# A support product in two bf16 parts, and eight of eleven symmetric sums done by accumulating DMAs

## The chip, the cores and the metric

The kernel runs on one core of one Trainium2 chip. The metric is the device time of one execution in microseconds (us); the median of three runs is used. The core has TensorE (matmuls, "PE" in the profile), VectorE ("DVE"), ScalarE ("ACT"), GpSimd ("POOL"), SyncE ("SP", which only issues DMAs here) and 16 DMA engines that all queues share.

## What is computed

The reference passes a matrix x (1354 x 512) through four graph layers with the same adjacency matrix adj (1354 x 1354), each followed by a residual and a layer norm. The change touches the first layer (L0) and the preparation of the second (L1):

```python
# L0: quantised support, then the product with adj
x  = act_quant(input, act_alpha, 4)              # levels 0..15 after scaling (negative x: below 0, not clipped)
support = relu(matmul(x / act_delta, weight_q / wgt_delta) * act_delta * wgt_delta)   # weight levels -7..7
support_q = act_quant(support, act_alpha2, 4)
output = matmul(adj / s, support_q / support_delta) * s * support_delta
x = layernorm(x + output)
# L1: the symmetric matrix of the second layer
adj_n = adjacent_mat((A + A.T) * 0.5)            # adds the identity, then dinv[:,None] * adj * dinv[None,:]
y = Coefficient2 @ adj_n @ x                     # Coefficient2 and A are adj
x = layernorm(x + y)
# L2: eight-head graph attention and an MLP; L3: masked attention. Not touched by the change.
```

## The kernel before

Nodes are padded to 1408 = 11 tiles of 128 (T = 11). Each engine has its own instruction list, written by hand in the order in which it runs; semaphores tie them together, and an instruction that waits holds everything behind it on its engine. There is no scheduler: the order is the code's.

The stage that the change touches ends at 132 us. Its work is:

- **Loads.** SyncE issues, in order: the weight, x transposed (four pieces of 128 features, `xT3`), parts of the L3 weights, adj transposed in four groups (`at_raw`, the 11 tiles in fp32, which lie in the buffer `r_s`), then the natural tiles of adj (`nat(t)`, L383) into four buffers in turn (`nat_buf`, two in `r_st` and two in `r_xs`). Tiles 0 to 3 are loaded at once; tile t + 4 waits for `s_lo`, the last use of buffer t % 4. Between them stand the load of x (4 and 7 tiles) and, behind `nat(7)`, two loads of 1 MB each (`wq_n`, `wk_n`, L403), so `nat(8)` stands behind these in the queue.
- **Levels of x.** VectorE scales and rounds each piece (`x_levels`, L871), ScalarE takes the rounding constant off again (L536); the pieces stay fp32.
- **Support product.** TensorE multiplies them with the weight levels, fp32 times fp32, tile by tile (L1440 to L1448), 4 matmuls a tile, into four PSUM banks. ScalarE applies relu (`sup_relu`), VectorE rounds (`quantise`) and thereby frees the bank.
- **Scale of adj.** The largest absolute row sum of adj transposed sets a power-of-two scale. ScalarE makes the sums of tiles 4 to 8 (`abs_row`), VectorE those of the other six (`abs_sum`). GpSimd takes the maximum over partitions; then `sig_ready` lets the splitting begin.
- **Splitting adj transposed.** For each tile, ScalarE writes the fp16 high part (L565) and VectorE the low part (L948); eight of the `quantise` calls stand between these on VectorE.
- **Quantised product.** TensorE: first four output tiles together, as the parts arrive (L1456), then tiles 4 to 10 one by one (L1465). Output tile t from 8 on needs `aq_read(t-7)`, that is, VectorE's `ln0_stats(t-8)`.
- **Symmetric sums.** For tile t, adj's natural tile + the transposed tile + twice the identity. For t < DMA_SUMS = 4, VectorE adds the identity to the transposed tile (L953) and GpSimd issues a DMA that adds this tile to the natural one in SBUF (L504). For the other seven, VectorE does both additions (`symmetric`, L970). Then ScalarE writes the high part and the row sums (`sym_hi`), VectorE the low part (`sym_lo`), over the place of the transposed tile.
- **End of the stage.** VectorE alternates `sym_lo` and `ln0_stats`, then makes the degrees (`degrees`, L984, ending in `deg_ready`), the last three `ln0_stats`, `ln0_scale`, and the fp16 parts of x (`x1_lo`, L1033). TensorE fills in products of L3's weights ("folds", L1483 to L1502); the last of them (L1496, L1500) waits for ScalarE's `fold_out(3)`, which itself stands behind `deg_ready`. Then TensorE begins the product of the symmetric matrix with x (L1475).

## Time and profile before

| | |
|---|---|
| Median of three runs (lowest, highest) | 953.07 us (952.36, 953.78) |
| The profiled execution's own time | 953.97 us |
| Its span, first to last instruction | 952.2 us |
| Mean granted TensorE clock over the span | 0.986 of full |
| Busy over the span | PE 908.9 us (95%), DVE 701.1 (74%), ACT 445.5 (47%), POOL 40.3 (4%) |
| DMA, mean of the whole span | 85 GB/s; issued from SyncE (q1) 61.00 MB, from GpSimd (q0) 19.52 MB |

The table is read as follows. The span is what the trace covers; the execution's own time is 1.8 us more. TensorE is busy nearly throughout, but busy shares are averages over stages: in the first 132 us VectorE, ScalarE and the DMA engines are much busier than their share of the whole says, and what a change there is worth depends on which of them hands over last to the next stage.

### The profile page before, as it was taken

The numbers are of one execution on the slowest core, as the hardware profiler recorded it, in microseconds if no ns is written. First come the engines' busy times: TensorE is split into PE (matmuls) and PEld (weight loads), VectorE is DVE, ScalarE is ACT, GpSimd is POOL, SyncE is SP. The second block draws the span as 40 slices with busy tenths as digits, with TensorE's granted clock in tenths as the row PEclk, the third lists the DMA queues.
The fourth block names the chain that finished last, engine by engine and source line by source line (L and its number), as shares of the span: only waits on it lengthen the run. The fifth ranks groups of instructions, "written<-read, shape, count | busy, mean of one in ns | idle before, by whom it ended". The sixth has DMA issues, their size and how long they took to land.

```text
span 952.2 us, 16151 instructions
## 1 busy us (share of the span) xinstructions
PE 908.9 (95%) x6129; PEld 613.8 (64%) x6129; DVE 701.1 (74%) x1399; ACT 445.5 (47%) x445; POOL 40.3 (4%) x52
## 2 busy tenths in 40 slices
PE   5999999999999999999999999998998999999994
PEld 2444454444445589999999999994545655655541
DVE  5797975217655798898898998976795566776774
ACT  4672450011111398898988988975322212112110
POOL 0010000000000000000000100100000000000000
PEclk9999979999999999999999999999999999999997
DMA  9879110005111054445434432220000011121110
GB/s 356 352 166 344 35 62 28 0 1 184 65 60 57 8 128 105 115 118 174 82 95 110 87 87 58 58 73 15 1 0 2 30 41 42 45 75 40 47 46 17
DMA packets 23228, 81.14 MB, mean 85 GB/s; under 512 B 2611, under 2 KB 4019, under 8 KB 23182
## 3 DMA queue, kind: packets, MB, share of 16 engines
q1 hardware_dynamic: 19150, 61.00, 17.8%
q0 software_dynamic: 4032, 19.52, 10.5%
q8 instruction: 30, 0.49, 0.2%
q14 instruction: 16, 0.13, 0.0%
...
## 4 chain that ended last, share of the span: by engine, by line
PE 42%; DVE 9%; issue 4%; ACT 3%; DVEq 0%; ACTq 0%
PE ps L1527 18%; PE ps L1627 12%; PE ps L1644 7%; PE ps L1775 1%; PE ps L1674 1%; DVE bns L962 1%; PE ps L1697 1%; DVE r_y L1319 1%; DVE r_x L967 1%; ACT r_st L683 1%; DVE rv L859 1%; DVE r_at L1371 1%; DVE pre L1312 1%; DVE amax L1273 0%; ACT r_s L717 0%
## 5 line engine op out<-in xcount | busy, mean ns | idle before, releaser
L1627 PE MATMUL ps<-r_s,r_st 128*128 (+2 forms) x1760 | 198.2, 269 | 0.0
L1627 PEld LDWEIGHTS ps<-r_s,r_st 128*128 128x128 f32 (+1 forms) x1760 | 195.1, 187 | 0.5
L1222 DVE CUSTOM_DVE_ANT_0 r_at<-r_at,r_s 128x1354 f32<-128x1354 f32 x88 | 137.8, 1566 | 3.1
L683 ACT ACTIVATE r_st<-ps 128x1408 f32<-128x1408 f32 x80 | 106.5, 1331 | 8.1 <-PE ps L1644 8.1
L1527 PE MATMUL ps<-r_y,r_s 128*128 (+3 forms) x924 | 107.1, 277 | 0.8 <-DVE r_s L1341 0.8
L1219 DVE SCALAR_TENSOR_TENSOR r_at<-r_at,es_pair 128x1354 f32<-128x1354 f32 x64 | 103.9, 1623 | 1.9 <-ACT r_at L660 0.9
L1527 PEld LDWEIGHTS ps<-r_y,r_s 128*128 128x128 f16 x924 | 69.0, 98 | 38.1 <-DVE r_s L1341 1.0
L1527 PE MATMUL ps<-r_at 128*128 128x512 f16 x363 | 82.5, 387 | 3.1 <-DVE r_at L1371 3.1
L1475 PE MATMUL ps<-r_xs,r_s 128*128 128x512 f16 x363 | 81.4, 388 | 0.0
L1475 PE MATMUL ps<-r_y,r_at 128*128 128x512 f16 x363 | 80.0, 379 | 0.0
L827 ACT ACTIVATE r_s<-r_s,nmax,k 128x1354 f32<-128x1354 f32 x11 | 16.7, 1517 | 119.3 <-DVE nmax L1366 119.3
L717 ACT ACTIVATE r_at<-r_at,nmax 128x1354 f32<-128x1354 f32 x44 | 62.5, 1422 | 12.6 <-DVE nmax L1222 12.4
L717 ACT ACTIVATE r_s<-r_at,nmax 128x1354 f32<-128x1354 f32 x44 | 62.5, 1422 | 11.3 <-DVE nmax L1222 10.1
L1527 PEld LDWEIGHTS ps<-r_at 128*128 128x128 f16 x363 | 35.7, 99 | 45.5 <-DVE r_at L1371 3.3
L1475 PEld LDWEIGHTS ps<-r_xs,r_s 128*128 (+1 forms) x363 | 36.1, 100 | 44.8 <-issue 2.8
L1644 PE MATMUL ps<-ident,r_s 128*128 128x128 f32 x484 | 60.5, 273 | 3.2 <-ACT r_s L717 3.2
L1475 PEld LDWEIGHTS ps<-r_y,r_at 128*128 (+1 forms) x363 | 35.6, 98 | 41.5
L1644 PE MATMUL ps<-ident,r_at 128*128 128x128 f32 x484 | 60.3, 273 | 0.6 <-ACT r_at L717 0.6
L1644 PEld LDWEIGHTS ps<-ident,r_s 128*128 128x128 f32 x484 | 54.1, 145 | 3.8 <-ACT r_s L717 3.8
L1644 PEld LDWEIGHTS ps<-ident,r_at 128*128 128x128 f32 x484 | 54.1, 145 | 1.1 <-issue 1.1
L1042 DVE SCALAR_TENSOR_TENSOR r_y<-ps,ycol,r_y 128x512 f16<-128x512 f32 x11 | 8.3, 751 | 51.4 <-ACT r_y L626 51.4
L640 ACT ACTIVATE r_xs<-ps 128x512 f16<-128x512 f32 x11 | 6.6, 597 | 75.1 <-PE ps L1552 75.1
...
## 6 DMA issues: line engine op xcount, KB each, us to landing
r_at<-r_at POOLq DMA_DIRECT2D x24, 677.0 KB, 5.3
r_st<-in_adj_dram SPq DMA_DIRECT2D x22, 677.0 KB, 4.0
r_at<-e_dst_rows SPq DMA_DIRECT2D x7, 1354.0 KB, 5.9
...
r_st<-in_adj_dram SPq DMA_DIRECT2D x6, 704.0 KB, 9.7
r_xs<-in_adj_dram SPq DMA_DIRECT2D x5, 704.0 KB, 11.5
r_y<-in_xT_dram SPq DMA_DIRECT2D x4, 704.0 KB, 11.4
...
```

The costliest lines, as they stand in the source:

```text
L683: nc.scalar.activation(PT[:, s % 2, :], src, ACT.Copy).then_inc(pt_ready, 1)
L717: nc.scalar.activation(PR[s % 2][:, 0:N], src, ACT.Exp, scale=-1.0, bias=top).then_inc(p_ready, 1)
L827: nc.scalar.activation(S3[:, b, 0:N], S3[:, b, 0:N], ACT.Exp, scale=kc(KAPPA), bias=nmax[:, b:b + 1], accum_out=rs3[:, b:b + 1]).then_inc( ...
L859: ch(v.scalar_tensor_tensor(out=h, in0=y, scalar=val, in1=y, op0=ALU.mult, op1=ALU.mult))
L962: ch(v.bn_stats(bns[:], pre[:, b, :]))
L967: return v.tensor_scalar(r_x[:, t, :] if dst is None else dst, pre[:, b, :], mv[:, 0:1], rv[:, 2:3], ALU.subtract, ALU.mult)
L1219: ch(v.scalar_tensor_tensor(out=dst, in0=drow[:, hh, 0, :], scalar=es_pair[:, s:s + 1], in1=drow[:, hh, 1, :], op0=ALU.add, op1=ALU.max))
L1222: v.tensor_tensor_reduce(out=dst, in0=dst, in1=mask[:, t, :], scale=-1.0, scalar=BIG, op0=ALU.add, op1=ALU.min, accum_out=top).then_inc(g_ ...
L1475: last = mm(out_bank, left(a, j), right[:, bb, j, :], start=(j == 0 and part == 0), stop=(j == T - 1 and part == 2))
L1527: last = mm(out, left(a, k), right(bb, k), start=(k == ks[0] and n == 0), stop=(k == ks[-1] and n == 2))
L1627: last = mm(ps[0:w, bank, c0:c0 + HW], PT[:, s % 2, j * P:j * P + w], Wh[:, j, bass.ts(h, 1), :].rearrange("p h d -> p (h d)"), start=(j = ...
L1644: last = tr(ps[:, 3 * (s % 2) + j // KD, bass.ts(j % KD, P)], PR[s % 2][:, bass.ts(j, P)], ident[:])
```

## The change

1. ScalarE writes the rounded levels of x as bf16 (`x_parts[0]`), and VectorE writes what bf16 lost as a second bf16 part (`x_low_part`, four new VectorE instructions). They lie in `r_at[:, 0, 3:11]`, the place of the fp16 high parts of tiles 3 to 10. The weight levels are written as bf16 (`w_lev`).
2. The support product takes both parts, bf16 times bf16: 88 matmuls. The first four tiles are walked by piece of x instead of by tile.
3. `abs_row` on ScalarE now covers tiles 0 to 6 and 9, and VectorE's `abs_sum` tiles 7, 8 and 10. Four of the first six `quantise` calls stand ahead of the maximum, two behind it; the other five stand in the first three steps of the splitting. ScalarE's splitting of tile 3 waits for the whole support product.
4. DMA_SUMS is 8: four more identity additions in the splitting on VectorE, four more accumulating DMAs on GpSimd, and only tiles 8, 9 and 10 are summed by VectorE.

The core of the diff:

```diff
-        DMA_SUMS = 4
+        DMA_SUMS = 8
-        ASUM_ACT = range(4, 9)
+        ASUM_DVE = (7, 8, 10)
             for t in range(DMA_SUMS):
-                pool.wait_ge(ld_nat[t], 16)
+                pool.wait_ge(ld_nat[t % 4], 16 * (t // 4 + 1))
                 pool.wait_ge(at_diag, t + 1)
-                nc.gpsimd.dma_start(nat_buf[t], at_raw[:, t, :], accum_op=ALU.add).then_inc(sym_landed[t], 16)
+                nc.gpsimd.dma_start(nat_buf[t % 4], at_raw[:, t, :], accum_op=ALU.add).then_inc(sym_landed[t % 4], 16)
...
-                nc.scalar.activation(xT3[:, k, :], xT3[:, k, :], ACT.Copy, bias=-ROUND).then_inc(xq_ready, 1)
+                nc.scalar.activation(x_parts[:, 0, k, :], xT3[:, k, :], ACT.Copy, bias=-ROUND).then_inc(xq_ready, 1)
...
             for t in range(T):
+                if t == X_ROW:
+                    act.wait_ge(sup_done, T)
                 nc.scalar.activation(r_at[:, 0, t, :], at_raw[:, t, :], ACT.Copy, scale=c(SIG)).then_inc(at_hi, 1)
-                if t + 3 < T:
-                    sup_relu(t + 3)
+                for u in range(2 * t + 6, min(2 * t + 8, T)):
+                    sup_relu(u)
...
+            def x_low_part(k):
+                dve.wait_ge(xq_ready, k + 1)
+                v.scalar_tensor_tensor(out=x_parts[:, 1, k, :], in0=xT3[:, k, :], scalar=ROUND, in1=x_parts[:, 0, k, :],
+                                       op0=ALU.subtract, op1=ALU.subtract).then_inc(x_low, 1)
...
             ch(v.tensor_scalar(wlev, wlev, c(NMEAN), c(RSTD), ALU.add, ALU.mult))
+            x_low_part(0)
...
-            for k in range(2, KD):
-                x_levels(k)
+            x_levels(2)
+            x_low_part(1)
+            x_levels(3)
+            x_low_part(2)
+            x_low_part(3)
...
             v.tensor_reduce(amax[:, 4:5], asum[:], AX_X, ALU.max).then_inc(amax_in, 1)
+            quantise(4)
+            quantise(5)
             dve.wait_ge(amax_out, 1)
...
-                        pe.wait_ge(xq_ready, k + 1)
-                    last = mm(ps[:, b, :], xT3[:, k, bass.ts(t, P)], wk3[:, k, :], start=(k == 0), stop=(k == KD - 1))
+            for t in range(4, T):
+                pe.wait_ge(q_ready, t - 3)
+                for k in range(KD):
+                    for part in range(2):
+                        last = mm(ps[:, SUP_BANK[t % 4], :], x_parts[:, part, k, bass.ts(t, P)], w_lev[:, k, :],
+                                  start=(k == 0 and part == 0), stop=(k == KD - 1 and part == 1))
```

ScalarE, before, from the second-last step of the levels of x (L536) to the first split tile (L565); L551 is `abs_row`, L546 is `sup_relu`:

```order
L536 ACTIVATE r_y<-r_y 128x1408 x2
L551 ACTIVATE r_at,asum<-r_s 128x1408 x2
L546 ACTIVATE pre<-ps,cs 128x512
L551 ACTIVATE r_at,asum<-r_s 128x1408
L546 ACTIVATE pre<-ps,cs 128x512
L551 ACTIVATE r_at,asum<-r_s 128x1408 x2
L546 ACTIVATE pre<-ps,cs 128x512
L565 ACTIVATE r_at<-r_s,cs 128x1408
```

The same place now; L541 are the levels, L556 is `abs_row`, L551 is `sup_relu`, L576 the first split tile:

```order
L541 ACTIVATE r_at<-r_y 128x1408 x2
L556 ACTIVATE r_at,asum<-r_s 128x1408 x4
L551 ACTIVATE pre<-ps,cs 128x512 x2
L556 ACTIVATE r_at,asum<-r_s 128x1408
L551 ACTIVATE pre<-ps,cs 128x512
L556 ACTIVATE r_at,asum<-r_s 128x1408
L551 ACTIVATE pre<-ps,cs 128x512
L556 ACTIVATE r_at,asum<-r_s 128x1408
L551 ACTIVATE pre<-ps,cs 128x512
L556 ACTIVATE r_at,asum<-r_s 128x1408
L551 ACTIVATE pre<-ps,cs 128x512
L576 ACTIVATE r_at<-r_s,cs 128x1408
```

Three `abs_row` and three `sup_relu` more stand ahead of the first split tile on ScalarE.

VectorE, before, from the last low parts of adj transposed (L948) through the symmetric stage; L981 is `sym_lo`, L973 and L975 are `symmetric`, L994 begins `ln0_stats`:

```order
L948 SCALAR_TENSOR_TENSOR r_at<-r_s,cs,r_at 128x1408 x2
L981 SCALAR_TENSOR_TENSOR r_s<-r_st,cs,r_s 128x1408 x2
L981 SCALAR_TENSOR_TENSOR r_s<-r_xs,cs,r_s 128x1408
L973 TENSOR_TENSOR r_st<-r_st,r_s 128x1408
L975 TENSOR_TENSOR r_st<-r_st,ident 128x128
L981 SCALAR_TENSOR_TENSOR r_s<-r_xs,cs,r_s 128x1408
L973 TENSOR_TENSOR r_st<-r_st,r_s 128x1408
L975 TENSOR_TENSOR r_st<-r_st,ident 128x128
L981 SCALAR_TENSOR_TENSOR r_s<-r_st,cs,r_s 128x1408
L973 TENSOR_TENSOR r_xs<-r_xs,r_s 128x1408
L975 TENSOR_TENSOR r_xs<-r_xs,ident 128x128
L981 SCALAR_TENSOR_TENSOR r_s<-r_st,cs,r_s 128x1408
```

The same stage now; L1004 is `sym_lo`, L1017 begins `ln0_stats`:

```order
L1004 SCALAR_TENSOR_TENSOR r_s<-r_st,cs,r_s 128x1408 x2
L1004 SCALAR_TENSOR_TENSOR r_s<-r_xs,cs,r_s 128x1408 x2
L1004 SCALAR_TENSOR_TENSOR r_s<-r_st,cs,r_s 128x1408 x2
L1017 SCALAR_TENSOR_TENSOR r_x<-ps,cs,r_x 128x512
L1020 BN_STATS bns<-r_x 128x6
```

The three `symmetric` pairs of this stretch are gone from VectorE (a fourth, behind the first four `ln0_stats`, too); the six `sym_lo` stand in a row, each behind a DMA of GpSimd that must have landed and behind ScalarE's `sym_hi`.

## Rows read from the trace of the kernel before

**Rows 1.** Windows, 0 to 132 us: length, engine busy (x), PEclk, DMA share, GB/s.

```profile
0.00:132.00 132.00, 118.90 (x415) 55.49 (x416) 107.60 (x189) 67.50 (x81) 5.95 (x15) 0.98 0.66 230
```

**Rows 2.** Timeline: start us, length us, engine, line, operation, tiles; end of the first stage.

```profile
123.75 0.23 DVE L990 TENSOR_SCALAR ycol<-dcol,cs 128x11 f32<-128x11 f32 x1
...
126.22 5.79 PE L1500 MATMUL ps<-bcol,r_y 128*128 128x1 f32 x32
...
131.07 1.41 DVE L1033 SCALAR_TENSOR_TENSOR r_xs<-r_x,dcol,r_xs 128x512 f16<-128x512 f32 x2
...
131.96 0.59 PE L1475 MATMUL ps<-r_xs,r_s 128*128 128x512 f16 x1
```

**Rows 3.** Timeline of VectorE, the stage of the symmetric sums.

```profile
70.63 3.28 DVE L981 SCALAR_TENSOR_TENSOR r_s<-r_st,cs,r_s 128x1408 f16<-128x1408 f32 x2
...
76.34 1.63 DVE L973 TENSOR_TENSOR r_st<-r_st,r_s 128x1408 f32<-128x1408 f32 x1 [0.84 <-DMA r_st<-in_adj_dram]
...
88.95 1.68 DVE L981 SCALAR_TENSOR_TENSOR r_s<-r_st,cs,r_s 128x1408 f16<-128x1408 f32 x1
...
98.76 1.68 DVE L981 SCALAR_TENSOR_TENSOR r_s<-r_xs,cs,r_s 128x1408 f16<-128x1408 f32 x1
...
101.96 1.59 DVE L973 TENSOR_TENSOR r_st<-r_st,r_s 128x1408 f32<-128x1408 f32 x1
...
103.79 1.68 DVE L981 SCALAR_TENSOR_TENSOR r_s<-r_xs,cs,r_s 128x1408 f16<-128x1408 f32 x1
```

**Rows 4.** Timeline of TensorE: the support product, then the quantised product.

```profile
25.84 21.73 PE L1447 MATMUL ps<-r_x,r_y 128*128 128x512 f32 x50 [0.21 <-ACT r_y L536]
...
62.59 12.68 PE L1456 MATMUL ps<-r_xs,r_at 128*128 128x512 f16 x58
```

**Rows 5.** Timeline of ScalarE, 23 to 38 us.

```profile
23.09 2.71 ACT L536 ACTIVATE r_y<-r_y 128x1408 f32<-128x1408 f32 x2
...
34.76 0.67 ACT L546 ACTIVATE pre<-ps,cs 128x512 f32<-128x512 f32 x1
...
35.33 1.36 ACT L551 ACTIVATE r_at<-r_s 128x1408 f16<-128x1408 f32 x1
...
36.69 1.36 ACT L551 ACTIVATE r_at<-r_s 128x1408 f16<-128x1408 f32 x1
```

**Rows 6.** Timeline of VectorE, 42 to 49 us.

```profile
42.17 0.15 DVE L932 TENSOR_SCALAR cs<-cs 128x1 f32<-128x1 f32 x1
...
43.97 1.69 DVE L948 SCALAR_TENSOR_TENSOR r_at<-r_s,cs,r_at 128x1408 f16<-128x1408 f32 x1 [0.64 <-ACT r_at L565]
...
45.90 1.68 DVE L948 SCALAR_TENSOR_TENSOR r_at<-r_s,cs,r_at 128x1408 f16<-128x1408 f32 x1
...
48.62 1.68 DVE L948 SCALAR_TENSOR_TENSOR r_at<-r_s,cs,r_at 128x1408 f16<-128x1408 f32 x1
```

**Rows 7.** SyncE's timeline; DMA issues of 83 to 85 us (KB, us to landing).

```profile
83.38 7.62 SPq L386 DMA_DIRECT2D r_st<-in_adj_dram  x2
...
r_st<-in_adj_dram SPq DMA_DIRECT2D x1, 704.0 KB, 12.5
```

**Rows 8.** Windows of 51:55 and 83:87; landing times of all issues at L504.

```profile
51.00:55.00 4.00, 4.00 (x11) 1.84 (x10) 3.93 (x6) 2.81 (x4) 1.75 (x3) 1.00 1.04 199
...
83.00:87.00 4.00, 4.00 (x21) 1.76 (x19) 0.35 (x1) 0.35 (x2) 0.00 (x0) 1.00 1.02 410
...
DMA to landing us min/median/max: 5.9/10.8/12.4
```

**Rows 9.** DMA issues of 331.9 to 334 us; landing times at L442, at L514.

```profile
r_at<-e_dst_rows SPq DMA_DIRECT2D x1, 1354.0 KB, 8.3
...
r_at<-r_at POOLq DMA_DIRECT2D x1, 677.0 KB, 10.3
...
DMA to landing us min/median/max: 5.9/5.9/8.3
...
DMA to landing us min/median/max: 5.3/5.3/10.3
```

More of the change, by code:

```diff
@@ L247, in build @@
         mean_ready, x_rounded, wq_ready, xq_ready = (sem(n) for n in ("mean_ready", "x_rounded", "wq_ready", "xq_ready"))
+        x_low = sem("x_low")
         sup_done, q_ready = sem("sup_done"), sem("q_ready")
@@ L250, in build @@
         sym_ready, s_hi, s_lo = sem("sym_ready"), sem("s_hi"), sem("s_lo")
-        at_diag, sym_landed = sem("at_diag"), [sem(f"sym_landed{t}") for t in range(DMA_SUMS)]
+        at_diag, sym_landed = sem("at_diag"), [sem(f"sym_landed{b}") for b in range(4)]
         aq_done, aq_read, x1_ready = sem("aq_done"), sem("aq_read"), sem("x1_ready")
@@ L550, in abs_row @@
                 act.wait_ge(ld_at[[a <= t < b for a, b in GROUPS].index(True)], 16)
-                nc.scalar.activation(r_at[:, 1, t, :], at_raw[:, t, :], ACT.Abs,
+                nc.scalar.activation(r_at[:, 1, t % 5, :], at_raw[:, t, :], ACT.Abs,
                                      accum_out=asum[:, t:t + 1]).then_inc(asum_ready, 1)
-            abs_row(4)
-            abs_row(5)
+            for t in range(4):
+                abs_row(t)
             act.wait_ge(cq_ready, 1)
             sup_relu(0)
+            sup_relu(1)
+            abs_row(4)
+            sup_relu(2)
+            abs_row(5)
+            sup_relu(3)
             abs_row(6)
-            sup_relu(1)
-            abs_row(7)
-            abs_row(8)
-            sup_relu(2)
+            sup_relu(4)
+            abs_row(9)
+            sup_relu(5)
             act.wait_ge(sig_ready, 1)
             for t in range(T):
+                if t == X_ROW:
+                    act.wait_ge(sup_done, T)
                 nc.scalar.activation(r_at[:, 0, t, :], at_raw[:, t, :], ACT.Copy, scale=c(SIG)).then_inc(at_hi, 1)
-                if t + 3 < T:
-                    sup_relu(t + 3)
+                for u in range(2 * t + 6, min(2 * t + 8, T)):
+                    sup_relu(u)
             def sym_hi(t):
                 if t < DMA_SUMS:
-                    act.wait_ge(sym_landed[t], 16)
+                    act.wait_ge(sym_landed[t % 4], 16 * (t // 4 + 1))
                 else:
@@ L891, in _ @@
             ch(v.tensor_scalar(wlev, wlev, -1.0, W_LEVELS, ALU.max, ALU.mult))
-            v.tensor_scalar(wlev, wlev, ROUND, ROUND, ALU.add, ALU.subtract).then_inc(wq_ready, 1)
-            for k in range(2, KD):
-                x_levels(k)
+            v.tensor_scalar(w_lev.rearrange("p k d -> p (k d)"), wlev, ROUND, ROUND, ALU.add, ALU.subtract).then_inc(wq_ready, 1)
+            x_levels(2)
[3 more added lines that the diff above has]
+            x_low_part(3)
             ch(v.tensor_scalar(c(C_Q), scs[:, 2:3], 1.0 / X_LEVELS, None, ALU.mult))
@@ L913, in abs_sum @@
                                 apply_absolute_value=True).then_inc(asum_dve, 1)
-            for t in range(ASUM_ACT[0]):
-                abs_sum(t)
+            abs_sum(7)
             quantise(0)
             quantise(1)
-            for t in range(ASUM_ACT[-1] + 1, T):
-                abs_sum(t)
+            abs_sum(8)
             quantise(2)
-            dve.wait_ge(asum_ready, len(ASUM_ACT))
-            dve.wait_ge(asum_dve, T - len(ASUM_ACT))
+            quantise(3)
+            abs_sum(10)
+            dve.wait_ge(asum_ready, T - len(ASUM_DVE))
+            dve.wait_ge(asum_dve, len(ASUM_DVE))
             v.tensor_reduce(amax[:, 4:5], asum[:], AX_X, ALU.max).then_inc(amax_in, 1)
+            quantise(4)
+            quantise(5)
             dve.wait_ge(amax_out, 1)
@@ L953, in _ @@
                     v.tensor_tensor(d, d, ident2[:], ALU.add).then_inc(at_diag, 1)
-                if 1 <= t < T - 2:
-                    quantise(t + 2)
+                for u in range(2 * t + 6, min(2 * t + 8, T)):
+                    quantise(u)
             dve.wait_ge(q_ready, T)
@@ L1439, in _ @@
             pe.wait_ge(wq_ready, 1)
-            for t in range(T):
-                b = SUP_BANK[t % 4]
-                if t >= 4:
-                    pe.wait_ge(q_ready, t - 3)
+            for part, ready in ((0, xq_ready), (1, x_low)):
                 for k in range(KD):
-                    if t == 0:
-                        pe.wait_ge(xq_ready, k + 1)
-                    last = mm(ps[:, b, :], xT3[:, k, bass.ts(t, P)], wk3[:, k, :], start=(k == 0), stop=(k == KD - 1))
+                    pe.wait_ge(ready, k + 1)
+                    for t in range(4):
+                        last = mm(ps[:, SUP_BANK[t], :], x_parts[:, part, k, bass.ts(t, P)], w_lev[:, k, :],
+                                  start=(part == 0 and k == 0), stop=(part == 1 and k == KD - 1))
+                        if part == 1 and k == KD - 1:
+                            last.then_inc(sup_done, 1)
+            for t in range(4, T):
[4 more added lines that the diff above has]
+                                  start=(k == 0 and part == 0), stop=(k == KD - 1 and part == 1))
                 last.then_inc(sup_done, 1)
```

4 lines of the change are left out of this document (added).

## The prediction

> **What bounds the kernel now.** I read the windows first. In the first 132 us TensorE is busy 118.9 us, VectorE 107.6 and ScalarE 67.5, and the DMA engines carry 0.66 of their full load [rows 1]. That doesn't say whose work ends the stage, so I read the end of it in the timeline. Two hand-overs meet there: VectorE gives the first low part of x at 131.07 and TensorE begins the next product at 131.96, directly behind the last fold (5.79 us from 126.22) [rows 2]. The code says what that fold waits for: ScalarE's `fold_out(3)`, which stands behind `deg_ready`, and `deg_ready` is VectorE's instruction of 123.75 to 123.98 [rows 2]. VectorE's road to 131.07 passes the same instruction. So the next stage starts 8.0 us after `deg_ready`, and **the question about every edit is what it does to `deg_ready`**, not to TensorE.
>
> Next, what holds `deg_ready`. From `symmetric(8)` at 101.96 and `sym_lo(7)` at 103.79 [rows 3] VectorE works without a gap through the remaining sums, low parts and statistics to 123.98. Anything that delays one of these two moves `deg_ready`, and the span, by as much. Before them stands the first low part of the symmetric matrix at 70.63 [rows 3], and before that the splitting of adj transposed from 43.97, which waits for the scale finished at 42.3 [rows 6]. TensorE's support product is nowhere on this chain.
>
> **Part 1, the support product.** Fifty fp32 records take 21.73 us, 0.435 each; 58 fp16 matmuls of the same 512 columns take 12.68, 0.219 each [rows 4]. 88 records before and 88 bf16 matmuls now: 38.2 less 19.2 saves TensorE 19.0 us. By the chain above this buys the span nothing by itself. TensorE's first quantised pass, 88 matmuls from 62.59, ended near 81.8; now it runs behind VectorE's low parts and ends about 1.7 us after the last of them, so some 8 us of the 19 reach this point as time and the rest become waits for VectorE. These 8 then become a longer wait in front of the last fold.
>
> **Part 2, the start of the chain.** The order of VectorE puts two low parts of x (1.6 us each, the spacing of such an instruction on 1408 columns, 3.28 less 1.68 [rows 3]) ahead of the last piece's levels. ScalarE's last level step ended at 25.80 (23.09 + 2.71) [rows 5]; it now ends 3.2 later, at 29.0. Behind it ScalarE has eight row sums at 1.36 (35.33 to 36.69) and five relus at 0.57 (34.76 to 35.33) [rows 5] before the maximum: 29.0 + 10.9 + 2.9 = 42.8. VectorE then takes the maximum, and has two `quantise` ahead of the scale. A `quantise` costs 0.79, from 45.90 to 48.62 less the 1.93 of a low part with its identity (43.97 to 45.90) [rows 6]. With the 0.9 of the five scale instructions the scale is ready at 42.8 + 0.3 + 1.6 + 0.9 = 45.6 against 42.3: 3.3 us later. The splitting gives most of it back. Before, it ran from 43.97 to 70.63, 26.7 us, with eight `quantise`, four identities and some waits. Now it has eight steps with an identity at 1.93, three at 1.6 and five `quantise` at 0.79: 24.2 us, from 47.3 to 71.5. ScalarE's new wait for the whole support product doesn't bite: `quantise(6)` frees the last tile's bank at about 50, its eight matmuls end near 52, and ScalarE comes to tile 3 at about 54. The first `sym_lo` therefore moves from 70.63 to 71.5: **0.9 us late**. If a relu or a bank ran late there, the whole splitting would move with it; I keep 2 us for that in the upper end.
>
> **Part 3, four more accumulating DMAs.** They take four `symmetric` off VectorE at 1.83 each (101.96 to 103.79 [rows 3]), 7.3 us. That is the gain if the sums arrive. What they cost is shown by the four there were: landings from 5.9 to 12.4 us after issue, because they queued behind each other, with the DMA engines at 1.04 of full load while moving 199 GB/s; plain loads move 410 GB/s at 1.02 [rows 8]. A tile is 704 KB, 0.72 MB: 3.6 us of all 16 engines for an accumulate against 1.8 for a load. In the trace of before they ran between 49 and 66 us, when nothing else was loading. The new four can't run there, because `nat(4)` needs `s_lo(1)`: their loads start only behind the first `sym_lo`, at 73.2.
>
> From there the DMA engines have no room. `nat(8)`, issued at 83.38, landed 12.5 us later, at 95.9 [rows 7], since x, `nat(6)`, `nat(7)` and the 2 MB of `wq_n` and `wk_n` were ahead of it and the load was 1.02 throughout [rows 8]. The slack was 101.96 less 95.9, 6.1 us. Now 4 x 3.6 = 14.5 us of accumulates fall into this backlog. Whoever goes first on the engines, the work is the same, so the later of `nat(8)` and sum 7 lands at 95.9 + 0.9 + 14.5 = 111.3. If it is `nat(8)`, `symmetric(8)` starts at 111.3 instead of 101.96, 9.3 later. If it is sum 7, ScalarE's high part (1.5) comes first and `sym_lo(7)` starts at 112.9 instead of 103.79, 9.1 later.
>
> That loads and accumulates add up, and don't overlap, rests on one place: a load of 1354 KB and an accumulate of 677 KB issued together landed after 8.3 and 10.3 us, where alone they took 5.9 and 5.3 [rows 9]. By the rates of [rows 8] the load is 1.39 MB / 0.410 = 3.4 us of work and the accumulate 0.69 / 0.199 = 3.5, so about 2 us pass before anything moves; the pair took 8.3 us behind these 2 for 6.9 us of work: additive, and 20% worse.
>
> VectorE sits idle meanwhile. Sum 4 and sum 5 (7.2 us of work from 79) share the engines with the load of x; at half rate sum 5 lands near 94, `sym_lo(5)` ends near 97, and the first `ln0_stats` frees a bank near 98. TensorE comes to output tile 8 at 73.3 + 88 x 0.219 = 92.5, so it waits about 5 us there too. It still is done with its folds but the last at about 122, far ahead of `deg_ready`. On GpSimd nothing is queued behind the waiting DMAs until a reduction at 175. On SyncE the only load behind the new waits that anyone misses is `nat(8)` to `nat(10)`, counted above.
>
> **The sum.** 0.9 late start + 14.5 of accumulates - 6.1 of slack = +9.3 us by `nat(8)`, +9.1 by sum 7; I take +9.2. The 7.3 us that VectorE saves and the 19.0 of TensorE are not on the path. `deg_ready` goes from 123.98 to about 133.2 and the next stage from 131.96 to 141.2; behind it nothing changes. The profiled execution took 953.97 us, so 963.2; it stands 0.9 above the median of 953.07, so the median goes to **962.3**.
>
> **The rivals.**
> (a) Plain price: beside plain loads an accumulate costs the engines no more than a load, 1.8 us. Then `nat(8)` lands at 95.9 + 0.9 + 7.2 = 104.0, 2.0 after its time: 955.1. For it: the 3.6 was seen only where accumulates ran alone, and may be waiting inside an engine. Against it: the pair of [rows 9]. The Trainium skill, "DMA: Bandwidth & Descriptors", section "Anatomy of one DMA", prices a DMA issued from GpSimd at 2.0 us plus its bytes by 436e3 per us; as an estimate from that page, 1.65 us of transfer per tile and a total of about 954.5. This case's trace doesn't agree: 199 GB/s at full load, 3.6 us. 10%.
> (b) Faster: accumulates run in gaps the loads leave, and hold up nobody. `nat(4)` landed at 76.34 [rows 3], now 77.2; sum 4 lands 5.9 later at 83.1, sum 5 another 3.6 later at 86.7; 1.5 and 1.6 on ScalarE and VectorE end `sym_lo(5)` at 89.9. The four `ln0_stats` take what they took between 90.55 and 96.91 (`sym_lo(5)` began at 88.95; `symmetric(7)` stood 1.85 ahead of 98.76 [rows 3]), 6.4, so `sym_lo(6)` starts at 96.3, 2.5 earlier than before: 950.6. It decides as soon as the accumulates add under 3.6 us in all to the landing of `nat(8)`. Against it, again, [rows 9] and the load of 1.02. 15%.
> (c) The change doesn't do what it says on TensorE: bf16 at the fp32 rate. It would move nothing on my chain but the wait for the whole support product: tile 10 would end at about 54 instead of 52. Under 1 us; 3%, within my forecast's range.
>
> **Chances and range.** My forecast 75% (its own range 958 to 967.5: below, 4.3 us if three tenths of the 14.5 hide in gaps of the loads; above, 5.2, which is 20% on the 26 us in which 14.5 of accumulates and some 11 of loads mix), (a) 10%, (b) 15% with a floor near 949.5, where the shorter splitting gives back its 0.9 too. A measurement of this kernel tells a difference of about 0.2%, 1.9 us, from none. Case (a) lies on that border and is split; slower 0.77, the same 0.08, faster 0.15. Range 950.5 to 967.5.
>
> **What the changed profile would show.** The support matmuls at 0.22 apart. The scale ready near 45.6 and the first `sym_lo` near 71.5; if either is off by more than 2 us, part 2 is wrong. Accumulates 4 to 7 landing 9 us or more after issue, with DMA load near 1.0 from 76 to 111 at 200 to 300 GB/s instead of 400. VectorE waiting for ScalarE's high parts between 78 and 95, and `symmetric(8)` or `sym_lo(7)` starting about 9 us late. TensorE idle before tile 8 and before the last fold. The prediction is wrong if the sums land within 6 us each beside the loads, or if `deg_ready` comes before 128.

## The result

Four runs of the changed kernel took 961.93 us in the median (961.74 to 962.39), four of the kernel before 952.72 (951.33 to 953.78): a ratio of 1.0107 on record, 95% interval 1.0095 to 1.0120. These two medians are 9.2 us apart, the ratio stands for 10.2, and against the kernel before as it was measured again with the experiments (952.15 to 952.31, 16 to 18 runs each) it is 9.6 to 9.8. Below, 9.6 us is used as the cost. 962.3 was predicted. The profiled execution took 962.39 us, its span is 960.6.

The page of the changed kernel, busy time by engine (PE 908.9, DVE 701.1, ACT 445.5 before), and GB/s in 40 slices; the last line is the GB/s of the kernel before:

```profile
PE 896.5 (93%) x6129; PEld 607.8 (63%) x6129; DVE 696.5 (73%) x1396; ACT 449.3 (47%) x451; POOL 43.6 (5%) x56
...
GB/s 359 344 164 281 214 22 66 0 0 147 92 67 58 1 103 105 120 110 168 103 98 58 115 99 74 50 37 58 0 1 1 30 40 41 40 80 40 43 49 17
...
GB/s 356 352 166 344 35 62 28 0 1 184 65 60 57 8 128 105 115 118 174 82 95 110 87 87 58 58 73 15 1 0 2 30 41 42 45 75 40 47 46 17
```

TensorE and VectorE both work less than before, and the kernel is slower. Slices 4 and 5 (72 to 120 us) say where to look: 281 and 214 GB/s, where the kernel before moved 344 and 35.

VectorE's timeline of the changed kernel, the instructions that answer to [rows 3] and the end of the stage in [rows 2]. The bracket is the idle time ahead of an instruction and what ended it:

```profile
71.25 3.28 DVE L1004 SCALAR_TENSOR_TENSOR r_s<-r_st,cs,r_s 128x1408 f16<-128x1408 f32 x2
...
89.63 1.68 DVE L1004 SCALAR_TENSOR_TENSOR r_s<-r_st,cs,r_s 128x1408 f16<-128x1408 f32 x1 [11.90 <-ACT r_s L585]
94.55 1.68 DVE L1004 SCALAR_TENSOR_TENSOR r_s<-r_st,cs,r_s 128x1408 f16<-128x1408 f32 x1 [3.24 <-ACT r_s L585]
...
104.80 1.69 DVE L1004 SCALAR_TENSOR_TENSOR r_s<-r_xs,cs,r_s 128x1408 f16<-128x1408 f32 x1 [2.21 <-ACT r_s L585]
...
109.62 1.62 DVE L996 TENSOR_TENSOR r_st<-r_st,r_s 128x1408 f32<-128x1408 f32 x1 [1.53 <-DMA r_st<-in_adj_dram]
...
131.45 0.23 DVE L1013 TENSOR_SCALAR ycol<-dcol,cs 128x11 f32<-128x11 f32 x1
...
138.76 3.40 DVE L1056 SCALAR_TENSOR_TENSOR r_xs<-r_x,dcol,r_xs 128x512 f16<-128x512 f32 x5
```

The first low part is 0.6 us later than before. Then come four waits, 11.90 + 3.24 + 2.21 + 1.53 = 18.9 us, three for ScalarE's high parts (each of which itself waits for its accumulate), the last for natural tile 8. `symmetric(8)` starts at 109.62 instead of 101.96, +7.7; `deg_ready` ends at 131.68 instead of 123.98, +7.7 again. The kernel before had two waits in this stretch, the 0.84 of [rows 3] and 3.73 ahead of tile 6; its timeline, with the first instruction of the last fold, which is needed below:

```profile
87.08 1.63 DVE L973 TENSOR_TENSOR r_xs<-r_xs,r_s 128x1408 f32<-128x1408 f32 x1 [3.73 <-DMA r_xs<-in_adj_dram]
...
125.31 1.05 PE L1496 MATMUL ps<-bqk,ones 128*128 128x1 f32 x8
```

The account closes: 0.6 late start + (18.9 - 4.6) of waits - 4 x 1.83 of sums that VectorE no longer does = +7.6. It also says which wait counts for how much. Without the last one, for natural tile 8, `symmetric(8)` would have started at 108.1, still 6.1 us later than before; the waits for the accumulates make up most of the loss.

What the waits stand behind, in the windows of the changed kernel (columns as in [rows 1]; the last two are DMA share and GB/s):

```profile
84.00:88.00 4.00, 4.00 (x21) 1.79 (x19) 0.00 (x0) 0.00 (x0) 0.00 (x0) 1.00 1.06 244
...
92.00:96.00 4.00, 0.45 (x3) 0.00 (x0) 1.45 (x1) 1.56 (x2) 0.85 (x1) 0.90 1.00 407
96.00:100.00 4.00, 3.05 (x8) 1.12 (x9) 3.85 (x10) 0.00 (x0) 0.86 (x1) 0.50 1.06 338
100.00:104.00 4.00, 4.00 (x16) 1.56 (x15) 2.44 (x8) 0.86 (x1) 0.00 (x0) 0.75 1.09 252
```

The DMA engines are full throughout these windows. They move 244, 252 and 338 GB/s where accumulates are under way for the whole window, and 407 in 92:96, where none is under way between 93.0 and 94.3. From 84 to 88 VectorE and ScalarE do nothing at all. In 92:96 TensorE has run out of work too.

Issues and landings of the changed kernel, timeline of SyncE's queue, GpSimd and ScalarE (SPq L391 is `nat`, POOL L509 the accumulate, ACT L585 the high part that waits for it):

```profile
91.34 5.26 SPq L391 DMA_DIRECT2D r_st<-in_adj_dram  x2
...
94.31 0.85 POOL L509 DMA_DIRECT2D r_xs<-r_s  x1 [12.32 <-DMA r_xs<-in_adj_dram]
96.06 0.86 POOL L509 DMA_DIRECT2D r_xs<-r_s  x1 [0.89 <-DMA r_xs<-in_adj_dram]
...
108.10 1.47 ACT L585 ACTIVATE r_s<-r_xs,cs 128x1408 f16<-128x1408 f32 x1 [3.40 <-DMA r_xs<-r_s]
```

Tile 8's load is issued at 91.34 and lands 18.3 us later, at 109.6; sum 7 is issued at 96.06 and lands at 108.1, 12.0 us later. The other three sums landed 10.4, 11.8 and 8.8 us after their issue. Tile 8's load was also issued 8.0 us later than before (91.34 against the 83.38 of [rows 7]), because its buffer comes free with `sym_lo(4)`, and that stood behind sum 4 until 89.63.

The rest of the 9 us comes behind `deg_ready`. The changed kernel's timeline of ScalarE and TensorE, and its windows:

```profile
131.76 0.60 ACT L594 ACTIVATE r_y<-ps 128x512 f32<-128x512 f32 x1 [5.59 <-issue]
...
132.41 1.87 PE L1525 MATMUL ps<-bqk,ones 128*128 128x1 f32 x8 [8.16 <-ACT r_y L594]
134.14 6.96 PE L1529 MATMUL ps<-bcol,r_y 128*128 128x1 f32 x32
140.97 1.44 PE L1504 MATMUL ps<-r_xs,r_s 128*128 128x512 f16 x3
```

```profile
128.00:132.00 4.00, 0.00 (x0) 0.00 (x0) 3.55 (x15) 0.24 (x1) 0.00 (x0) 0.67 0.00 0
132.00:136.00 4.00, 3.59 (x17) 3.59 (x18) 3.81 (x10) 4.00 (x7) 0.00 (x0) 0.50 0.18 68
136.00:140.00 4.00, 4.00 (x20) 4.00 (x20) 3.55 (x17) 1.13 (x3) 0.00 (x0) 0.50 0.00 0
140.00:144.00 4.00, 4.00 (x14) 2.07 (x14) 3.65 (x7) 4.00 (x7) 0.00 (x0) 0.50 0.00 0
144.00:148.00 4.00, 4.00 (x15) 1.54 (x14) 2.57 (x4) 2.12 (x5) 0.00 (x0) 0.70 0.10 32
```

TensorE has been idle for 8.16 us and the granted clock is at 0.50, its lower level (1.2 GHz), when the last fold starts. The fold's two parts take 1.87 and 6.96 us, where they took 1.05 and 5.79 (the row above, [rows 2]). VectorE's low part of x came 7.7 us later than before (138.76 against 131.07), so the next stage could have started at 139.7 (before, it started 0.89 us behind this instruction, and so it does in e2 below); it waits for the fold instead and starts at 140.97, 9.29 us behind `deg_ready` instead of 7.98. That is 7.7 + 1.3 = 9.0 us at the start of the next stage. The two profiled executions are 8.4 us apart (962.39 and 953.97), so what lies behind this point took 0.6 us less, which is within its scatter (see the table below).

The Trainium skill ("TensorE: Matmul & The Clock Gate", section "What's actually happening") says of the clock: "the default state is throttled, and activity releases the throttle". The rows agree that the clock is low behind the idle time. They do not show a quick release: TensorE works from 132.41 on, and the granted clock is still 0.50 in 140:144 and 0.70 in 144:148.

### The profile page after: what moved, and what is told of

It reads as the page before. It is cut to its first block, busy times and chain, and to the rows that moved or that the text cites. A ratio compares the mean times of both kernels' runs of the same rounds, so it can differ in the third digit from the quotient of the medians.

```text
span 960.6 us, 16163 instructions
## 1 busy us (share of the span) xinstructions
PE 896.5 (93%) x6129; PEld 607.8 (63%) x6129; DVE 696.5 (73%) x1396; ACT 449.3 (47%) x451; POOL 43.6 (5%) x56
## 2 busy tenths in 40 slices
DMA packets 23804, 84.03 MB, mean 87 GB/s; under 512 B 2675, under 2 KB 4083, under 8 KB 23758
## 4 chain that ended last, share of the span: by engine, by line
PE 41%; DVE 9%; issue 4%; ACT 3%; DVEq 0%; ACTq 0%
PE ps L1556 18%; PE ps L1656 12%; PE ps L1673 7%; PE ps L1804 1%; PE ps L1703 1%; DVE bns L985 1%; PE ps L1726 1%; DVE r_y L1342 1%; DVE r_x L990 1%; ACT r_st L694 1%; DVE rv L870 1%; DVE r_at L1394 1%; DVE pre L1335 1%; DVE amax L1296 0%; ACT r_s L728 0%
## 5 line engine op out<-in xcount | busy, mean ns | idle before, releaser
L1673 PE MATMUL ps<-ident,r_at 128*128 128x128 f32 x484 | 60.3, 273 | 0.0
```

What stands on the lines that cost most here:

```text
L1673: last = tr(ps[:, 3 * (s % 2) + j // KD, bass.ts(j % KD, P)], PR[s % 2][:, bass.ts(j, P)], ident[:])
```

## The experiments

All runs in one table, with the degrees' working. "n" is the number of tiles behind the first four that the DMA sums. D is the time from VectorE's first low part to the end of `deg_ready` in the profiled execution, "waits" the sum of VectorE's idle times between with a named cause.

| run | median us | ratio to before (95%) | n | first low | waits | D | 48.8 + waits - 1.83 n |
|---|---|---|---|---|---|---|---|
| before | 952.2 | | 0 | 70.63 | 4.57 | 53.35 | 53.4 |
| changed | 961.93 | 1.0107 (1.0095-1.0120) | 4 | 71.25 | 18.88 | 60.43 | 60.3 |
| e1: four accumulates | 952.01 | 0.9996 (0.9986-1.0006) | 0 | 70.12 | 3.59 | 52.36 | 52.4 |
| e2: fold early | 962.79 | 1.0109 (1.0091-1.0126) | 4 | 72.44 | 18.87 | 60.42 | 60.3 |
| e3: loads early | 957.40 | 1.0051 (1.0034-1.0068) | 4 | 72.44 | 13.25 | 54.57 | 54.7 |
| e4: plain copies | 955.61 | 1.0033 (1.0019-1.0047) | 4 | 72.65 | 13.02 | 54.62 | 54.5 |
| e5: before, eight accumulates | 962.03 | 1.0101 (1.0082-1.0119) | 4 | 70.90 | 19.67 | 61.24 | 61.1 |
| e6: four, loads early | 950.88 | 0.9986 (0.9975-0.9998) | 0 | 70.28 | 1.58 | 50.28 | 50.4 |
| e7: e6 and fold early | 948.89 | 0.9967 (0.9954-0.9980) | 0 | 71.27 | 1.35 | 50.05 | 50.1 |
| e8: e7 and tiles 6, 9 | 946.66 | 0.9944 (0.9928-0.9961) | 2 | 70.99 | 2.56 | 47.66 | 47.7 |
| e9: e7 and tiles 4 to 7 | 955.52 | 1.0041 (1.0026-1.0056) | 4 | 71.67 | 13.40 | 54.75 | 54.9 |
| e10: e7 and tiles 5, 7, 9 | 949.36 | 0.9979 (0.9964-0.9994) | 3 | 71.50 | 5.38 | 48.71 | 48.7 |

The 48.8 is the row of before, 53.35 less 4.57 (48.78), and 1.83 a sum on VectorE by [rows 3]. With these two numbers and the waits, D comes out within 0.15 us in every run. Such an account closes for any engine that works through its list in order, so it does not say yet that VectorE is the one that counts. That it is, the rest of the span shows: from the end of `deg_ready` to the end of the profiled span it is 825.3 to 829.0 us in all twelve profiles, while `deg_ready` itself ends anywhere from 118.65 to 132.86. So what an edit is worth in this stage is the sums that it takes off VectorE less the waits that it opens, and up to 3.7 us from one profile to another comes from behind. (The median of before is that of the last two batches, 952.15 and 952.25; the first batch had 952.31.)

### e1: the support product alone

```diff
-        DMA_SUMS = 8
+        DMA_SUMS = 4
```

> The changed kernel with its fourth part undone: four accumulating DMAs, tiles 4 to 10 summed by VectorE; the bf16 support product and the new order of the splitting stay. Theory of the DMA backlog: the support product saves TensorE its 19 us and moves nothing else; the first low part of the symmetric matrix starts near 70 us (four identities fewer than in the changed kernel's 71.25), nat(8) lands near 96 again, the degrees are ready near 123.5 (131.68 in the changed kernel), and the last fold behind them still runs at the lower clock (about 1.3 us). In all 953 to 954.5 us, no faster than before. Rival, that the support product or the new order of row sums costs the time: it stays near 962. Rival, that the support product gains once the DMAs are out of its way: 945 or less.

952.01 us, no difference from before, and 1 us under what was expected. Its timeline of VectorE and TensorE:

```profile
85.59 1.63 DVE L996 TENSOR_TENSOR r_xs<-r_xs,r_s 128x1408 f32<-128x1408 f32 x1 [2.44 <-DMA r_xs<-in_adj_dram]
...
122.25 0.23 DVE L1013 TENSOR_SCALAR ycol<-dcol,cs 128x11 f32<-128x11 f32 x1
...
123.21 1.86 PE L1525 MATMUL ps<-bqk,ones 128*128 128x1 f32 x8 [6.74 <-ACT r_y L594]
124.94 6.96 PE L1529 MATMUL ps<-bcol,r_y 128*128 128x1 f32 x32
131.76 3.57 PE L1504 MATMUL ps<-r_xs,r_s 128*128 128x512 f16 x8
```

VectorE waits 2.44 us for tile 6, 1.3 less than before, and the degrees are 1.5 us earlier than before (122.48). The fold, behind 6.74 us of idle TensorE, again takes 1.86 and 6.96, and the next stage starts 0.2 us earlier than before. The support product's saving on TensorE buys an idle time ahead of the fold, and behind it the fold runs at the lower clock. All of the change's 9.6 us is with the four accumulates.

### e5: the accumulates alone

The kernel before with `DMA_SUMS = 8` and the changed kernel's counting of the semaphores by buffer; the support product stays in fp32.

```diff
-        DMA_SUMS = 4
+        DMA_SUMS = 8
...
-                    act.wait_ge(sym_landed[t], 16)
+                    act.wait_ge(sym_landed[t % 4], 16 * (t // 4 + 1))
```

> The kernel before with its eight accumulates alone: tiles 4 to 7 summed by accumulating DMA, the support product left in fp32. Theory A (the accumulates' DMA time is the whole of the change's price, the support product neither helps nor harms): VectorE reaches its degrees at 123.98 + 7.7 to 9.3 us, that is 131.7 to 133.3 us, and the time is 961 to 963 us, the changed kernel's within 1 us. Rival B (the bf16 support product and the other split of the absolute sums cost something of their own, or give something): 959 us or less, or 965 us or more. The last fold should again find TensorE idle for 8 us and run at half the clock (1.8 and 7 us instead of 1.05 and 5.8).

962.03 us, degrees at 132.14, both as theory A had them. The end of the degrees and the last fold in its timeline of VectorE and TensorE:

```profile
131.91 0.23 DVE L990 TENSOR_SCALAR ycol<-dcol,cs 128x11 f32<-128x11 f32 x1
...
134.60 6.96 PE L1500 MATMUL ps<-bcol,r_y 128*128 128x1 f32 x32
```

TensorE had been idle for 7.28 us ahead of this fold, though its support product was as slow as before: late degrees alone are enough for the low clock. With e1 this shows from both sides that the two parts add up, the one about zero and the other +9.9.

### e4: the same transfers, without the add

```diff
-                nc.gpsimd.dma_start(nat_buf[t % 4], at_raw[:, t, :], accum_op=ALU.add)...
+                kw = dict(accum_op=ALU.add) if t < 4 else {}
+                nc.gpsimd.dma_start(nat_buf[t % 4], at_raw[:, t, :], **kw)...
```

The sum of tiles 4 to 7 is left out: their buffers hold adj transposed alone.

> The changed kernel, but the DMAs of tiles 4 to 7 on GpSimd copy the transposed tile over the natural one instead of adding it (the sum of these four tiles is left out). Same queue, same bytes named, same waits. If an accumulate costs the engines 3.6 us because it reads its destination as well and a copy inside SBUF costs 1.8 to 2, some 6 to 7 us of backlog go: nat(8) lands near 103, the degrees are ready near 125, about 955 us. Rival: what costs is that GpSimd's DMA moves data inside SBUF, or how its queue shares the engines; then a plain copy costs the same 3.6 us and the time stays near 962.

955.61 us, 6.3 less than the changed kernel and near the 955 expected; the degrees came at 127.27, not near 125. Two of its windows:

```profile
84.00:88.00 4.00, 4.00 (x20) 1.83 (x19) 0.00 (x0) 0.66 (x1) 0.00 (x0) 1.00 1.04 424
...
96.00:100.00 4.00, 4.00 (x20) 1.84 (x19) 3.28 (x11) 0.00 (x0) 0.00 (x0) 1.00 1.05 405
```

The load of the engines is the same as in the changed kernel, but at 405 and 424 GB/s instead of 338 and 244, and the four copies landed in 8.6, 7.0, 7.1 and 8.5 us. Both profiles count the same bytes (84.03 MB) and packets (23804). So it is the adding, not the issue from GpSimd or the path inside the memory, that makes an accumulate dear.

The Trainium skill ("DMA: Bandwidth & Descriptors", section "Anatomy of one DMA") prices the transfer of a DMA from GpSimd at its bytes by 436e3 per us, as an estimate 1.65 us for 0.72 MB. This case's rate for plain copies agrees (0.72 / 0.41 = 1.8), that for accumulates doesn't (3.6 alone in [rows 8], 3.3 here by the backlog, below).

But even with plain copies the time is still 3.3 us over that of before, since VectorE waits 9.81 us for tile 4.

### e3: the other loads out of the way

`wq_n`, `wk_n` and x, but for two tiles, are issued ahead of natural tile 4, as soon as their regions come free.

```diff
-            sp.wait_ge(sup_done, T)
...
+            sp.wait_ge(x_low, KD)
             for dst, src in ((wq_n, wq), (wk_n, wk)):
                 sp.dma_start(dst, src.rearrange("(k p) d -> p k d", p=P)).then_inc(ld_qk, 16)
-            for t in range(8, T):
+            sp.wait_ge(wq_ready, 1)
+            sp.dma_start(r_x[:, 0:X_A, :], xr[:, 0:X_A, :]).then_inc(ld_x, 16)
+            sp.dma_start(r_x[:, LN_A:T, :], xr[:, LN_A:T, :]).then_inc(ld_xT[0], 16)
+            sp.wait_ge(sup_done, T)
+            sp.dma_start(r_x[:, X_A:LN_A, :], xr[:, X_A:LN_A, :]).then_inc(ld_xT[0], 16)
+            for t in range(4, T):
                 nat(t)
```

> The changed kernel with eight accumulating DMAs, but 3.9 of the 3.9 MB that stood between the natural tiles in SyncE's queue (x, and the two L3 weights of 1 MB each) are issued ahead of the accumulates: weights and nine of eleven tiles of x behind nat(3), the last two tiles of x behind the support product. Theory of the backlog: sums 4 to 7 and nat(8) no longer queue behind them, sum 4 lands about 6 us after its load and sum 5 near 87; symmetric(8) starts near 100 instead of 109.6, the degrees are ready near 122 to 123: 952 to 954 us. Rival, the length of the chain load, sum, high part, low part through one buffer: VectorE still waits for it, and less than 4 us of the 9 come back, 958 or more.

957.40 us, 4.5 less than the changed kernel: about half of the loss, and between the 952 to 954 of the one theory and the 958 of the other. Natural tile 8 is now there when it is asked for. Yet VectorE's first wait stays, in its timeline:

```profile
90.44 1.68 DVE L1003 SCALAR_TENSOR_TENSOR r_s<-r_st,cs,r_s 128x1408 f16<-128x1408 f32 x1 [11.53 <-ACT r_s L584]
93.84 1.68 DVE L1003 SCALAR_TENSOR_TENSOR r_s<-r_st,cs,r_s 128x1408 f16<-128x1408 f32 x1 [1.72 <-ACT r_s L584]
```

The sums landed 10.2, 10.0, 10.8 and 10.6 us after issue, hardly sooner than with x, wq and wk in between, for four accumulates and the natural loads still stand on top of each other, as one of its windows shows:

```profile
88.00:92.00 4.00, 4.00 (x21) 1.80 (x19) 1.56 (x1) 1.56 (x2) 0.86 (x1) 1.00 1.05 214
```

The wait for tile 4 was not the other loads' doing: 4.5 of the 9.6 us came back, and what is left goes with the chain of tile 4 itself. It must be loaded, added and turned into a high part while VectorE has nothing else to do: the sum was issued at 78.65, and ScalarE began the high part at 88.85.

### e2: the last fold ahead of the degrees

```diff
             fold_out(2)
+            fold_out(3)
             act.wait_ge(aq_done, T)
             act.wait_ge(deg_ready, 1)
-            fold_out(3)
```

> The changed kernel, but ScalarE copies the fourth fold out of PSUM before it waits for the degrees, so TensorE runs the last fold at once and not 8 us later at half clock. Theory: the hand-over to the next stage (140.97 us) is set by this fold, 1.3 us later than it need be, and falls back to VectorE's first low part of x (138.76 us, ready near 139.5): about 1.4 us gained, 960.5 us. Rival: the next product, which starts at half clock in any case, loses as much again after a longer idle time of TensorE: no change, 961.9.

962.79 us, no gain: the theory had 960.5, the rival 961.9. TensorE's timeline:

```profile
28.90 7.03 PE L1467 MATMUL ps<-r_x,r_at 128*128 128x512 bf16 x20 [2.29 <-ACT r_at L541]
...
127.90 1.05 PE L1525 MATMUL ps<-bqk,ones 128*128 128x1 f32 x8 [3.51 <-ACT r_y L594]
128.81 6.20 PE L1529 MATMUL ps<-bcol,r_y 128*128 128x1 f32 x32
...
140.84 4.42 PE L1504 MATMUL ps<-r_xs,r_s 128*128 128x512 f16 x10 [5.82 <-DVE r_xs L1056]
```

The edit does its work: the fold is out of the way, and the next stage starts 7.98 us behind `deg_ready` (132.86), as before, with VectorE ahead of it. From the end of `deg_ready` to ScalarE's first result of the next product (L637) it is 18.27 us in e2 and 19.36 in the changed kernel, so in the trace 1.1 of the fold's 1.3 us arrive, and the loss that the rival expected there is not seen. What the edit gives back, this execution had lost at the front. The same twenty bf16 matmuls, behind the same idle time, took 4.49 us in the changed kernel's profile. Its row, and then a window of the changed kernel and of e2:

```profile
28.89 4.49 PE L1467 MATMUL ps<-r_x,r_at 128*128 128x512 bf16 x20 [2.29 <-ACT r_at L541]
```

```profile
28.00:32.00 4.00, 3.11 (x15) 1.47 (x16) 3.15 (x6) 4.00 (x6) 0.00 (x0) 1.00 1.02 418
```

```profile
28.00:32.00 4.00, 3.10 (x8) 1.18 (x9) 3.16 (x6) 4.00 (x6) 0.00 (x0) 0.50 1.03 421
```

At 0.50 the last of them comes 2.5 us later, the first relu on ScalarE 1.2 us later (35.39 instead of 34.18), and with it the maximum, the scale and the first low part (72.44 instead of 71.25). e3, e4 and e7 have the same late front in their profiles (0.50 in this window); e1, at 0.62 and 0.53 in part of this stretch, has not. Nothing in e2 touches this place. Whether e2's other three executions had the late front too, no profile shows, so what the fold's edit is worth in the median is not settled by this run.

### e6 and e7: the loads early, with four accumulates

e6 is e1 with the load order of e3, e7 is e6 with the edit of e2.

> The changed kernel with four accumulates, and wq, wk and x loaded ahead of natural tile 4 where their regions come free, so that only natural tiles are loaded after the support product. With four accumulates (952.0 us) VectorE waited 1.15 us for natural tile 4 and 2.44 us for tile 6, and was else busy from its first low half (70.12 us) to the degrees (122.48 us). Theory A (VectorE sets the end of this stage as soon as no transfer does): both waits go, so the degrees come at 118.9 us, and the time is 948.5 us, 950 if the last fold runs at the low clock as it did there. Rival B (the loads were hidden, and TensorE's adjacency product sets the next stage): the degrees come earlier but the time stays at 951 to 952.5 us.

> As the run with four accumulates and early loads, and ScalarE copies the fourth fold row ahead of its waits for the adjacency product and the degrees, so that TensorE's last fold comes right behind the product. Theory A (what the low clock of the last fold cost, 1.3 us, comes back as soon as the fold is no longer behind 6 to 8 us of idle TensorE): 1.0 to 1.5 us under that run, 947 to 948 us, last fold in 5.8 to 6.2 us and the next stage 8.0 us behind the degrees. Rival B (the fold is on the path in either place, as moving it did not pay with eight accumulates, 962.8 against 961.9 us): the same time within 0.5 us.

950.88 and 948.89 us: e6 between theory A (948.5 to 950) and rival B (951 to 952.5), e7 2.0 under e6, where 1.0 to 1.5 was expected. VectorE's wait for tile 6 is gone; the one for tile 4 stayed (1.58 and 1.35 us), which the expectation had taken for gone, and the degrees come at 120.56 and 121.32 instead of 118.9. TensorE's timeline of e6:

```profile
122.51 6.96 PE L1528 MATMUL ps<-bcol,r_y 128*128 128x1 f32 x32
129.34 71.02 PE L1503 MATMUL ps<-r_xs,r_s 128*128 128x512 f16 x322
```

and of e7:

```profile
117.56 1.05 PE L1524 MATMUL ps<-bqk,ones 128*128 128x1 f32 x8
118.48 3.71 PE L1528 MATMUL ps<-bcol,r_y 128*128 128x1 f32 x32
...
129.31 20.86 PE L1503 MATMUL ps<-r_xs,r_s 128*128 128x512 f16 x87 [7.12 <-DVE r_xs L1055]
```

From the end of `deg_ready` to the next stage it is 8.78 us in e6 and 7.99 in e7. The trace thus shows 0.8 us for the fold's place; the medians are 2.0 apart. But ScalarE takes up the first result of the next product 17.54 us behind the degrees in e6 (138.10) and 17.32 in e7 (138.64): of the 0.8 only 0.2 arrives, because in e7 the next product itself starts at the low clock, behind 7.12 us of idle TensorE. Where the 2.0 of the medians are from stays open; the two intervals just touch. The profiled execution of e6 is the fastest of its twelve (948.22), and that of e7 has the late front described under e2 (first low part at 71.27, 70.28 in e6), so these two profiles don't stand for their medians.

### e8, e9 and e10: which tiles the DMA sums

Each is e7 with another set of tiles, as a list in place of a count:

```diff
-            for t in range(DMA_SUMS):
+            for n, t in enumerate(DMA_SET):
...
-                if DMA_SUMS <= t + 1 < T:
+                if t + 1 < T and t + 1 not in DMA_SET:
```

> As the run before it, with tiles 6 and 9 summed by accumulating DMA too (the set is 0, 1, 2, 3, 6 and 9 instead of 0 to 3), so that an accumulate stands between two or three tiles that VectorE sums. Theory A (an accumulate costs nothing where the loads do not queue and VectorE has other tiles while it lands, and frees 1.9 us of VectorE): the degrees come 3 to 4 us earlier, about 115 to 116 us, and the time is 944 to 945.5 us. Rival B (the chain of one buffer, load, accumulate, high, low, is too long even once: about 4 + 6 + 1.5 us for each tile): VectorE waits 2 to 4 us for each of the two tiles, and the time is 947 to 951 us.

> All eight first tiles summed by accumulating DMA as in the changed kernel, with the early loads and ScalarE's early copy of the fourth fold row. It differs from the run with six (946.7 us) only in which tiles are summed by DMA: 4, 5, 6 and 7 in a row, instead of 6 and 9. Theory A (what costs is that VectorE has no tile to sum while four load-accumulate-high chains stand behind each other, and the DMA engines do both): VectorE waits 8 to 12 us for tile 4's high half, the degrees come at 126 to 127 us, the time is 955.5 to 957 us. Rival B (the loads in the way and the cold last fold were the cost, and the accumulates are not): 948 us or less.

> As the run with six accumulates, with tiles 0 to 3, 5, 7 and 9 summed by accumulating DMA, every second tile behind the fourth. Theory A (an accumulate is free as long as VectorE has two or three tiles between, about 14 us, against some 12 us of load, accumulate and high half): one sum less on VectorE, 1.9 us, degrees at 116 to 117 us, time 944.5 to 945.5 us. Rival B (every second tile is too often: the accumulates and the loads of 0.72 MB queue behind each other, and a wait of 2 us or more opens at tile 5 or 7): 946.5 to 949 us.

e8, with tiles 6 and 9, is the fastest: 946.66 us, 5.5 less than before (ratio 0.9944). It is 2.2 us under e7, and the two intervals overlap a little (0.9954 to 0.9980 against 0.9928 to 0.9961); the profiles agree with a gain, 2.4 us in D. In its timeline of VectorE, GpSimd and ScalarE the only wait is that for the load of tile 4:

```profile
78.42 1.62 DVE L996 TENSOR_TENSOR r_st<-r_st,r_s 128x1408 f32<-128x1408 f32 x1 [2.56 <-DMA r_st<-in_adj_dram]
...
82.12 0.85 POOL L509 DMA_DIRECT2D r_xs<-r_s  x1 [21.64 <-DMA r_xs<-in_adj_dram]
...
91.03 1.47 ACT L585 ACTIVATE r_s<-r_xs,cs 128x1408 f16<-128x1408 f32 x1 [5.60 <-DMA r_xs<-r_s]
...
93.42 1.60 DVE L996 TENSOR_TENSOR r_xs<-r_xs,r_s 128x1408 f32<-128x1408 f32 x1
...
118.42 0.23 DVE L1013 TENSOR_SCALAR ycol<-dcol,cs 128x11 f32<-128x11 f32 x1
```

Sum 6 is issued at 82.12 and its high part starts at 91.03, 8.9 us later. That is no shorter than in the changed kernel, but VectorE had the sum of tile 5, the low parts of 4 and 5 and then four `ln0_stats` to do (its row of 93.42 is the sum of tile 7), and didn't wait. Two sums gave 3.7 us; 1.2 of it went to a longer wait for tile 4 (2.56 instead of 1.35). The degrees came at 118.65 and not at the 115 to 116 expected, by this wait and because the expectation counted from degrees at 118.9, where e7 itself came to 121.32.

e9, with the whole block 4 to 7, is at 955.52 (955.5 to 957 expected): 6.6 us slower than e7, where the DMA sums the first four alone, and 8.9 slower than e8. e10, with 5, 7 and 9, falls between: 949.36. VectorE's timeline of e9, and of e10:

```profile
89.89 1.68 DVE L1003 SCALAR_TENSOR_TENSOR r_s<-r_st,cs,r_s 128x1408 f16<-128x1408 f32 x1 [11.75 <-ACT r_s L584]
```

```profile
88.88 1.69 DVE L1004 SCALAR_TENSOR_TENSOR r_s<-r_st,cs,r_s 128x1408 f16<-128x1408 f32 x1 [2.87 <-ACT r_s L585]
```

In e10 sum 5 is issued at 80.86 and its high part starts at 87.28, only 6.4 us later, but VectorE has no more than the low parts of tiles 3 and 4 and the sum of tile 6 to do meanwhile. The wait of 2.87 takes more than the 1.83 that its sum saves. Sum 7 took 6.4 us too (89.29 to 95.69) and opened no wait, for four `ln0_stats` stand ahead of its low part. The expectation named this as the rival (a wait of 2 us or more at tile 5 or 7, 946.5 to 949 us), and it held but for 0.4 us. Against e7, which is 0.5 us faster in the median, e10 shows no difference: the intervals lie over each other. Tiles 7 and 9 alone, without 5, were not run.

## Why the prediction was right, and where it was not

**What decides.** That `deg_ready` carries the stage, and not TensorE, held: over twelve profiles it moves by 14.2 us, and the rest of the span behind it by 3.7.

**Part 1.** The bf16 matmuls are 0.22 us apart where the granted clock is 1.00 (20 in 4.49 us), as predicted, and 0.35 apart in e2 (20 in 7.03 us), where it was 0.50 for most of them. That the saving buys the span nothing was shown by e1. TensorE's busy time fell by 12.4 us and not by 19.0. The last fold at the lower clock accounts for 2.0 of the difference, which the prediction did not count; the rest was not traced.

**Part 2.** The scale was ready at 45.24 (45.6 predicted) and the first low part came at 71.25 (71.5): +0.6 instead of +0.9. The late relu for which the prediction kept 2 us does occur, 1.2 us in e2's profile; in the working of the upper bound, 5.2 us for the mixed transfers, these 2 us don't appear.

**Part 3, the mis-sized term.** The prediction put 14.5 us on the backlog, four accumulates of 3.6. Tile 8 landed at 109.6, that is 13.1 behind the 95.9 of before and the 0.6 of the start: 3.3 us for each. Between the two ends that the prediction kept, 1.8 and 3.6, the value was near the upper. With it the sum reads 0.6 + 13.1 - 6.1 = +7.6 at `deg_ready` (7.7 measured) and not +9.2; that it closes is no test, as the 13.1 was read off this same landing. What tests the mechanism is the rest: sum 7 and tile 8 landed within 1.5 us of each other, whoever went first; e3 took loads out of the backlog and e4 the add out of the accumulates, and both gave time back, 4.5 and 6.3 us. TensorE's wait ahead of output tile 8 was 4.50 us (5 predicted), sum 5 landed at 93.0 (94).

**What the sum left out.** The prediction let the time hang on the landing of tile 8 or sum 7 alone, and took VectorE's idle time before that as harmless. But VectorE came to `symmetric(8)` only at 108.1, held by sums 4, 5 and 6, so the landing at 109.6 decided the last 1.5 us, and the waits for the sums would have cost 6.1 by themselves. A shorter backlog therefore gives back less than its own length: in e3, with x and the weights out of the way, tile 8 is there in time, and 11.53 us of waiting for sum 4 remain.

**The step that missed: "behind it nothing changes".** The prediction had said itself that TensorE's 8 us would become a longer wait in front of the last fold, and then kept 7.98 us from `deg_ready` to the next stage. That wait left the fold at the lower clock, and the fold, which before had ended just as the next stage's first input was ready, came 1.3 us behind it: 9.29. That the total of 962.3 is so near to 961.93 is in part luck: 1.5 too much at `deg_ready` (0.3 of it from part 2, the rest from part 3) and 1.3 too little here cancel.

**The rivals.** (a), an accumulate at the price of a load, is what e4 made of the kernel: 955.61, where the rival had said 955.1. The mechanism is not the rival's, though: it had tile 8 land 2.0 us late, while in e4 no wait is for tile 8, and `symmetric(8)` starts 3.3 us late (105.22) behind 13.0 us of waits for the copies. (b), accumulates that hide, was seen in e8, but only where they are spaced, and not for four in a row even with the loads out of the way (e9).
